# A decoder layer with slot experts: combine weights fetched behind the last expert, two more expert units ahead of the stream

### Which function is being tuned?

```python
def _L0_ffn_ref(x, slot_query, ...):          # H = E = NS = 16, F = 2048, D = 512
    q = jnp.broadcast_to(slot_query, (Bx, NS, D))
    o = q + _mha(q, x, x, d_Wq, d_bq, d_Wk, d_bk, d_Wv, d_bv, d_Wo, d_bo)   # slots look at all tokens
    h = _layernorm(o.reshape(Bx, E, S, D), e_ln_g, e_ln_b)
    u = jax.nn.silu(einsum('besd,edf->besf', h, e_W1) + e_b1)               # one expert per slot
    g = jax.nn.silu(einsum('besd,edf->besf', h, e_Wg) + e_bg)
    y = einsum('besf,efd->besd', u * g, e_W2) + e_b2
    o = o + y.reshape(Bx, NS, D)
    return _mha(x, o, o, c_Wq, c_bq, c_Wk, c_bk, c_Wv, c_bv, c_Wo, c_bo)    # tokens look at the slots
x = _layernorm(x + _L0_ffn_ref(x, ...))
```

### Which lines change?

Five units of expert 1 are fetched ahead instead of three. The two new ones come in halves of 1.05 MB, into the four places that the combine matrices had. The combine matrices follow the last expert's units in the queue, and the last quarter of the last unit comes in two parts with semaphores of their own. The experts' biases come in two transfers in all, where GpSimd fetched two small ones for each expert. In the slots' chain, the sums of the earlier tiles are divided ahead, so that the last tile's are multiplied and added in one operation; the first sequence's attention products go ahead of the last tile's; the value bias is multiplied in ahead; two copies are divided between ScalarE and VectorE. Combining is in the same block as the experts, so the stages' ends all lie behind it. Its first two scores come ahead of the products that make `vo`.

```diff
-EXTRA = 3
+EXTRA = 5
+HALF = UNIT // 2
...
+def fetch_half(sp, io, dst, arrived, e, unit, j):
+    kind, half = unit // 2, unit % 2
+    if kind < 2:
+        src = (io["e_W1"], io["e_Wg"])[kind].rearrange("e (p k) f -> e p (k f)", p=P)[e, :, half * UNIT + j * HALF:half * UNIT + (j + 1) * HALF]
+    else:
+        src = io["e_W2"].rearrange("e (q p s) n -> e q p (s n)", q=4, p=P)[e, 2 * half + j, :, :]
+    sp.dma_start(dst, src).then_inc(arrived, 16)
...
-            slots["keep_busy"](pe, 8)
+            slots["output_bias"](pe)
             turn_x2(pe, LAST, 1)
             turn_slots(pe, LAST - 1)
             slot_scores(pe, LAST, 1)
             weigh_tokens(pe, LAST - 1, 0)
-            slots["keep_busy"](pe, 6)
+            slots["attend"](pe, 0, (0, 1))
             turn_slots(pe, LAST)
             weigh_tokens(pe, LAST, 1)
-            slots["keep_busy"](pe, 10)
+            slots["attend"](pe, 0, (2, 3))
             slots["turn_tokens"](pe, 1)
             slots["multiply"](pe)
+            combine["start"](pe, slots)
+            combine["multiply"](pe)
...
+                if at_end(t):
+                    scale_rows(act, t - 1, 1 - u, half - 1 + u)
...
-                scale_rows(act, t, u, half)
+                if not (isinstance(t, int) and t == LAST - 1):
+                    scale_rows(act, t, u, half)
...
+            slots["divide_earlier"](dve, last_alpha)
             for m in range(SM):
-                add_token(dve, LAST, 1, m)
-                dve.wait_ge(s["z_added"], 2 * LAST + m + 1)
-                slots["divide_tokens"](dve, 1, m)
+                dve.wait_ge(s["z_done"], 2 * LAST + m + 1)
+                slots["add_last"](dve, m, (TOK, TO)[m][:])
+            slots["take_last_tokens"](dve)
...
+            if final and half == 1:
+                for i in range(4):
+                    down(weights, 2, i)
+                for part in range(2):
+                    pe.wait_ge(last_in[part], 16)
+                    for i in (2 * part, 2 * part + 1):
+                        last = down(weights, 3, i)
...
     def stream(sp):
-        sp.wait_ge(s["zn_turned"], BATCH * SM)
-        combine_weights(cwo, io["c_Wo"], "(k p) n -> p k n")
-        sp.wait_ge(s["ao_done"], 1)
-        combine_weights(cwk, io["c_Wk"], "(p k) n -> p k n")
-        combine_weights(cwv, io["c_Wv"], "(p k) n -> p k n")
-        sp.wait_ge(s["wo_done"], 1)
-        combine_weights(cwqT, io["c_WqT"], "(k p) n -> p k n")
+        sp.wait_ge(s["slots_pe"], ZN_TURNED)
+        fetch_half(sp, io, extra[4][0], extra_in[4], 1, 4, 0)
+        sp.wait_ge(s["slots_pe"], AO_DONE)
+        fetch_half(sp, io, extra[3][0], extra_in[3], 1, 3, 0)
+        fetch_half(sp, io, extra[4][1], extra_in[4], 1, 4, 1)
+        sp.wait_ge(s["slots_pe"], WO_DONE)
+        fetch_half(sp, io, extra[3][1], extra_in[3], 1, 3, 1)
...
         experts(sp, step)
+        combine_weights(cwk, io["c_Wk"], "(p k) n -> p k n", s["kv_w_in"])
+        combine_weights(cwv, io["c_Wv"], "(p k) n -> p k n", s["kv_w_in"])
+        combine_weights(cwqT, io["c_WqT"], "(k p) n -> p k n", s["cwq_in"])
         sp.wait_ge(unit_used[slot_of(0, EXPERTS - 1)], EXPERTS - 1)
         fetch_turned(sp, io, hold, 0, 0)
+        combine_weights(cwo, io["c_Wo"], "(k p) n -> p k n", s["cwo_in"])
         fetch_turned(sp, io, hold, 1, 1)
         fetch_tokens(sp, io, hold, 0, 0)
...
+    def divide_earlier(dve, alpha):
+        nc.vector.tensor_tensor(keep[:], alpha[:], rsum[:, 1, :], ALU.mult).then_inc(s["shares_done"], 1)
+        dve.wait_ge(s["shares_done"], 1)
+        for m in range(SM):
+            z = hold["z"][:, 1, m, :]
+            nc.vector.tensor_scalar(z, z, keep[:, m:m + 1], None, ALU.mult).then_inc(s["shares_done"], 1)
+
+    def add_last(dve, m, products):
+        z = hold["z"][:, 1, m, :]
+        dve.wait_ge(s["shares_done"], m + 2)
+        nc.vector.scalar_tensor_tensor(z, products, rsum[:, 1, m:m + 1], z, ALU.mult, ALU.add).then_inc(s["zn_done"], 1)
...
+    def start(pe, slots):
+        m2_out, kb_out, vbd_done = slots["counts"]
+        pe.wait_ge(slots["tail_act"], m2_out)
+        score(pe, 0, 0, 0, 0)
+        pe.wait_ge(slots["tail_dve"], vbd_done)
+        score(pe, 1, 1, 0, 0)
+        slots["value_outputs"](pe)
+        turn(pe, 0, 0)
+        pe.wait_ge(slots["vo_out"], BATCH * SM)
```

More of the change, by code:

```diff
@@ L857, in tokens_stage, with cross_rows @@
         first = mixer_parts(nc, io, hold, mt)
-        with Stage(nc, "crs") as st, Stage(nc, "exp") as et:
+        with Stage(nc, "crs") as st, Stage(nc, "exp") as et, Stage(nc, "cmb") as ct:
             slots = expert_parts(nc, io, hold, ring, ring_in, et)
-            cross_rows(nc, io, hold, ring, ring_in, st, first, slots)
-def cross_rows(nc, io, hold, ring, ring_in, st, first, slots):
+            combine = combine_parts(nc, io, hold, ct)
+            cross_rows(nc, io, hold, ring, ring_in, st, first, slots, combine)
+def cross_rows(nc, io, hold, ring, ring_in, st, first, slots, combine):
     wq, wo, qbias = hold["q_w"], hold["o_w"], hold["qbias"]
@@ L1222, in _ @@
             slots["fetch_extra"](sp, 2)
+            sp.wait_ge(s["res_done"], TILES)
+            slots["fetch_biases"](sp)
             store_x2(sp, LAST, 1)
@@ L1225, in _ @@
             slots["stream"](sp)
+            combine["feed"](sp)
         @block.tensor
@@ L1340, in _ @@
             slots["activate"](act)
+            combine["activate"](act)
         @block.vector
@@ L1434, in _ @@
             tiles(pool, step)
+            slots["spread_bias"](pool)
             pool.wait_ge(s["o_done"], TILES)
@@ L1440, in _ @@
                 pool.wait_ge(x2T_stored[u], 16 * TILES // 2)
-            slots["biases"](pool)
+            slots["clear"](pool)
+            combine["shift"](pool)
 def expert_parts(nc, io, hold, ring, ring_in, st):
     dwv, dwo, space = hold["dwv"], hold["dwo"], hold["space"]
-    extra = [space[:, at:at + UNIT] for at in (A_AT, B_AT, C_AT)]
     d = Place(space, D_AT, hold["rows_at"])
     znT = d.sb([P, KC, BATCH, SROWS])
+    extra = [[space[:, at + j * HALF:at + (j + 1) * HALF] for j in range(2)] for at in (A_AT, B_AT, C_AT)]
+    extra.append([w[:].rearrange("p k n -> p (k n)") for w in (dwv, dwo)])
+    extra.append([hold["z"][:].rearrange("p b m d -> p (b m d)"), znT[:].rearrange("p k b r -> p (k b r)")])
     up = d.sb([P, FQ])
@@ L1466, in expert_parts @@
     cbqb = d.sb([P, GROUPS, P])
-    bias = [d.sb([P, 2, FQ]) for i in range(2)]
     hold["kb2"] = d.sb([P, BATCH, GROUPS, HG * SLOTS])
@@ L1511, in unit_of @@
         if isinstance(e, int) and e == 1 and unit < EXTRA:
-            pe.wait_ge(extra_in[unit], 16)
-            return extra[unit][:]
+            pe.wait_ge(extra_in[unit], 16 if unit < 3 else 2 * 16)
+            return extra[unit]
         pe.wait_ge(ring_in[slot_of(unit, e)], 16 * (uses(unit, e) + 1))
-        return ring[:, slot_of(unit, e), :]
+        return [ring[:, slot_of(unit, e), j * HALF:(j + 1) * HALF] for j in range(2)]
     def release(last, e, unit):
@@ L1528, in expert @@
     def expert(pe, e, u, half):
+        first = isinstance(e, int) and e == 0
+        final = isinstance(e, int) and e == EXPERTS - 1
         pe.wait_ge(s["hm_done"], e + 1)
@@ L1541, in expert @@
                     release(last, e, 2 * w + k // 2)
-            if w == 0:
-                pe.wait_ge(bias_in[u], 32 * (half + 1))
+            if w == 0 and first:
+                pe.wait_ge(s["rows_in"], 4 * 16)
             for q in range(4):
-                last = nc.tensor.matmul(bank[w][q * ROWS:(q + 1) * ROWS, :], pm[u][:, q, :], bias[u][:, w, :], start=False, stop=True)
+                last = nc.tensor.matmul(bank[w][q * ROWS:(q + 1) * ROWS, :], pm[u][0:4 * EXPERTS, q, :], bias[0:4 * EXPERTS, w, :], start=False, stop=True)
             last.then_inc(s["up_done"], 1)
+        if final:
+            keep_busy(pe, 6, 4)
         pe.wait_ge(s["gu_done"], e + 1)
@@ L1551, in expert, with down @@
         last.then_inc(s["gu_turned"], 1)
+        if final:
+            keep_busy(pe, 4, 4)
         pe.wait_ge(s["guT_done"], e + 1)
-        first = isinstance(e, int) and e == 0
-        final = isinstance(e, int) and e == EXPERTS - 1
+        def down(weights, q, i):
+            return nc.tensor.matmul(bank[3][q * ROWS:(q + 1) * ROWS, :], guT[:, i, q * ROWS:(q + 1) * ROWS], weights[q % 2][:, i * D:(i + 1) * D],
+                                    start=first and i == 0, stop=final and i == 3, skip_group_check=True)
         for half in range(2):
             weights = unit_of(pe, e, 4 + half)
[L1557 to L1562, removed]
+            if final and half == 1:
[5 more added lines that the diff above has]
+                        last = down(weights, 3, i)
+            else:
+                for i in range(4):
+                    for j in range(2):
+                        last = down(weights, 2 * half + j, i)
             release(last, e, 4 + half)
@@ L1653, in constants, with clear @@
```

(204 more changed lines are left out.)

389 lines of the change are left out of this document (126 added, 263 removed).

### What does the profiler show before the change?

How to read it: one execution, slowest core, us unless ns; L and a number is a source line. 1 busy time by engine, 2 the same in 40 slices (tenths; PEclk the granted TensorE clock), 3 DMA queues, 4 the chain that set the end, 5 groups by cost and what they waited for, 6 DMA issues and landing times. The chain is left out here.

```text
span 1571.8 us, 26619 instructions
## 1 busy us (share of the span) xinstructions
PE 1376.2 (88%) x10011; PEld 866.8 (55%) x10011; DVE 803.4 (51%) x2195; ACT 449.4 (29%) x938; POOL 235.4 (15%) x214
## 2 busy tenths in 40 slices
PE   6899999999999999999999989856666666678996
PEld 3777777777677777777777755211111111126663
DVE  0646676767777676767676753000000000004997
ACT  2434434334144444444444431000000000002332
POOL 1111111011022121212222221000000000001221
PEclk9899999999999999999999999998988998889998
DMA  9342233122211421153111156999999999972663
GB/s 355 122 147 80 69 95 95 53 82 81 81 56 61 158 105 58 43 192 125 47 53 47 47 210 265 415 426 424 427 426 423 426 427 424 426 298 68 201 201 134
DMA packets 75259, 309.28 MB, mean 197 GB/s; under 512 B 9692, under 2 KB 14940, under 8 KB 57513
## 3 DMA queue, kind: packets, MB, share of 16 engines
q1 hardware_dynamic: 71720, 293.23, 48.5%
q10 hardware_dynamic: 2432, 14.68, 2.7%
q0 software_dynamic: 1024, 0.27, 0.1%
HBM read 274.33 MB, written 33.82 MB: 196 GB/s over the span
## 5 line engine op out<-in xcount | busy, mean ns | idle before, releaser
L1538 PE MATMUL mix_scores<-all_ring,all_space 128*32 128x512 f32 x976 | 146.0, 709 | 102.1 <-DMA all_ring<-in_e_W 53.9
L1574 DVE TENSOR_TENSOR all_space<-all_space 128x512 f32<-128x512 f32 x16 | 11.1, 694 | 396.6 <-ACT all_space L1583 396.6
L175 PE MATMUL mix_bank<-all_ring,all_space 128*128 128x256 f32 x672 | 156.8, 387 | 2.1 <-POOL all_ring L1419 2.1
L1538 PEld LDWEIGHTS mix_scores<-all_ring,all_space 128*32 128x32 f32 x976 | 29.9, 118 | 205.2 <-DMA all_ring<-in_e_Wg 79.2
L175 PEld LDWEIGHTS mix_bank<-all_ring,all_space 128*128 128x128 f32 x672 | 126.6, 192 | 28.6 <-issue 9.0
L1583 ACT ACTIVATE all_space<-mix_scores 128x512 f32<-128x512 f32 x32 | 19.1, 597 | 428.7 <-PE mix_scores L1545 428.7
L1151 POOL TENSOR_TENSOR all_space<-all_space 128x1232 f32<-128x1232 f32 x32 | 72.2, 2257 | 396.4 <-DVE all_space L1113 396.4
L1560 PE MATMUL mix_scores<-all_ring,all_space 128*32 128x512 f32 x512 | 114.6, 657 | 15.7 <-DVE all_space L1577 12.6
L930 PE MATMUL mix_bank<-all_space 128*128 128x128 f32 x1024 | 119.8, 275 | 0.0
L969 PE MATMUL mix_bank<-all_space 128*128 128x512 f32 x256 | 117.6, 603 | 0.8 <-ACT all_space L1034 0.8
L930 PEld LDWEIGHTS mix_bank<-all_space 128*128 128x128 f32 x1024 | 116.9, 192 | 0.7 <-issue 0.5
(11 more groups left out here) (282 smaller groups left out, 2292.0 us busy)
## 6 DMA issues: line engine op xcount, KB each, us to landing
all_ring<-in_e_W SPq DMA_DIRECT2D x58, 2048.0 KB, 26.3
all_ring<-in_e_Wg SPq DMA_DIRECT2D x29, 2048.0 KB, 27.3
all_ring<-in_xT SPq DMA_DIRECT2D x8, 1024.0 KB, 7.7
all_ring<-scratch_rates SPq DMA_DIRECT2D x64, 128.0 KB, 4.2
all_z<-in_x SPq DMA_DIRECT2D x16, 512.0 KB, 4.5
all_space<-scratch_x SPq DMA_DIRECT2D x32, 256.0 KB, 2.8
scratch_x<-all_space SPq DMA_DIRECT2D x32, 256.0 KB, 2.0
scratch_x2T<-all_space SPq DMA_DIRECT2D x32, 256.0 KB, 2.0
```

What stands on the lines that cost most here:

```text
L175: last = nc.tensor.matmul(bank[:, i * BT:(i + 1) * BT], hold["win"][:, k, m * P:(m + 1) * P], hold["xT"][b % 2][:, k, :], start=(k == 0), ...
L1538: last = nc.tensor.matmul(bank[w][q * ROWS:(q + 1) * ROWS, :], hm[u][:, k, :], weights[:, at:at + FQ], start=(k == 0), stop=False)
```

### How fast was the old version?

| | |
|---|---|
| time of three runs | 1572.14, 1575.49, 1576.46 us |
| median | 1575.49 us |
| profiled execution, its own time | 1573.41 us |
| its span | 1571.8 us |
| TensorE busy | 1376.2 us (88%) |
| VectorE busy | 803.4 us (51%) |
| ScalarE busy | 449.4 us (29%) |
| GpSimd busy | 235.4 us (15%) |

### Did it help?

Run time went down by 1.1%.

The changed kernel takes 1558.67 us in the median of four runs (1556.61 to 1559.06); the kernel before took 1574.9 us beside it (1572.14 to 1576.46). The ratio is 0.9893, with a 95% interval of 0.988 to 0.9905: 16.2 us less. The profiled execution took 1559.06 us, with a span of 1557.3 us (before 1573.41 and 1571.8).

The account below looks back on a forecast made before the run. The experts wait for weights with transfer engines full at 426 GB/s, so the stream's start, bytes and tail set the time. Savings of 9.9 + 4 + 2 + 3 = 19 us give 1556 us, range 1548 to 1566.

Parts of the forecast that it names:

- the sum of 19 us: Whole kernel: 9.9 us of stream bytes, 4 of earlier start, 2 of tail and 3 of joined block saved, giving 1556 us.
- The start of the stream: Slots' chain ahead of the first expert, which began at 964.39: shorter attention products, split additions and add-and-divide save 4 us.
- The stream's bytes: Expert weight stream: two units of 2.1 MB fetched ahead leave it 4.2 MB less at 426 GB/s, saving 9.9 us.
- The tail behind the last weights: From last expert weights to combine products, 11 us before: last unit comes in parts, key and value matrices behind, saving 2 us.
- The joined block: Combining after the experts: scores need only the query product, ready 4 us earlier; stage exits move to the end; net 3 us.
- The way to slower: Matrices behind the last unit delay combining 9.9 us, chain gains nothing, exits add 3.2 us: about 1579 us; slower 0.02.

### Why the time was forecast rightly, and which terms were not

The main cause of the 16.2 us is the stream of expert weights: it starts 4.8 us earlier and takes 13.5 us less (419.3 us instead of 432.8 from the first expert product to the last gate products). Of these 13.5 us some 6.4 are the two units that are fetched ahead, and the rest is the thirty-two small bias transfers that are gone, which the forecast had left out. The two traces, in us from the start of the span (these two executions differ by 14.4 us, the medians by 16.2):

| | before | after | gained so far |
|---|---|---|---|
| first expert product | 964.39 | 959.63 | 4.8 |
| last gate products of the last expert | 1397.21 | 1378.93 | 18.3 |
| key products | 1414.14 | 1395.21 | 18.9 |
| bias scores' copy, last step before the scores | 1423.23 | 1407.53 | 15.7 |
| first score | 1430.70 | 1407.33 | 23.4 |
| first output addition | 1447.33 | 1428.04 | 19.3 |
| last normalised rows | 1566.11 | 1548.84 | 17.3 |
| end of the span | 1571.8 | 1557.3 | 14.5 |

**The time, 1556 us in a range of 1548 to 1566: right.** The median is 1558.67. The reading that the experts wait for weights and that the stream's start and length set the end was right. That the sum of 19 us came so near is in part luck: the bytes, the tail and the joined block were put too large by some 3.5, 1.4 and 2 us, and TensorE's clock, which took some back, was not in it; the biases, not in it either, were worth 6 to 7 us of the stream and made up for these.

**The start of the stream, 4 us: the size right, the reasons only in part.** It is 4.8 us by the trace, and the first fetch into the ring moves by the same (966.38 to 961.61 us). I had counted 1.9 us for half of the attention products going ahead; they gave nothing, since the same 32 instructions, at half the width, still take 3.79 us after 3.81. The additions split over two engines gave their 0.6 us (products to the next products 4.55 us after 5.16). The rest came earlier: 1.3 us are there already in the last tiles, where TensorE's instructions are the same in both kernels, so no run shows that they come from the change; 1.6 us come where TensorE no longer waits for ScalarE (1.53 us before), which I had not named. What the last tile's add-and-divide gave is not separated from this, and no run took the chain back alone.

**The stream's bytes, 9.9 us: the mechanism right, the size too large.** I had divided the 4.2 MB that the stream no longer carries by its 426 GB/s. With three units ahead instead of five the stream took 6.4 us longer and the kernel 1565.66 us. The 4.2 MB are worth 9.9 us, but a hole of 3.5 us opens at 990 us (277 GB/s instead of 426 for 10 us): TensorE then works from five buffers outside the ring and frees only one inside it. The step that failed was to divide bytes by the rate without asking whether the queue keeps buffers to fill.

**The biases, nothing: this term was missing, and it is as large.** The kernel before fetched 8 KB of biases twice for each expert through GpSimd. The sum had nothing for their 0.27 MB. With these transfers alone replaced by two in all, the stream of the kernel before took 7.3 us less and the kernel 3.9 us less; put back into the changed kernel, with nothing reading them, they made the stream 6.2 us longer and the time 4.1 us (2.7 by the ratios). So the 13.5 us by which the stream shrank are 6.4 from the units and 6 to 7 from the biases, and the two add up. The sign was in the rows that I had quoted: in the stretch from 1400 to 1410 us the transfers had a share of 0.35, and I read that as all engines stopping at 1403.5. By the rate they were fifteen engines that stopped at about 1404 and one that went on to 1410 at 26 GB/s.

**The tail behind the last weights, 2 us: too large.** Gate weights to key products gains 0.6 us (18.3 to 18.9). My 11 us between the last weights and the key products were in truth 7: TensorE still waited for the last weights at 1407.19, and the key products ran at 1414.14. The forecast that the matrices behind the last unit would not be waited for held: the key products waited 0.38 us, and for VectorE.

**The joined block, net 3 us: too large; no gain shows in the time.** With combining in a block of its own again the kernel took 1559.63 us (ratio 0.9892 against 0.9893, known to about 4.4 us). Up to the first output addition the join gains about 4 us (20.5 against 24.5 us from the bias scores' copy), and the exits of the stages give back 2.7 at the end (6.9 us behind the last rows against 4.2), so 1.3 us are left. I had also taken an addition for `vo` at 1426.83 for the query product, and so counted 4 us between it and the first score at 1430.70; the last step that the score needs was done at 1423.84, 6.9 us ahead of it. The first score does come 23.4 us earlier, but that is not a gain that lasts: the third score waits for the products and additions that make `vo` (TensorE idle 2.18 us at 1420.81, for VectorE), so the first output is only 19.3 us earlier.

**The clock, not in the sum, takes some 5 us back in these rows of the profiled execution.** The granted clock of the changed kernel, by stretch of 2 us:

```profile
1392.00:1394.00 2.00, 1.63 (x8) 1.44 (x8) 0.69 (x1) 0.00 (x0) 0.99 (x2) 1.00 1.00 383
1394.00:1396.00 2.00, 1.62 (x8) 0.92 (x12) 0.29 (x1) 0.00 (x0) 0.00 (x0) 0.74 1.05 389
1396.00:1398.00 2.00, 2.00 (x16) 0.39 (x8) 0.00 (x0) 0.60 (x1) 0.00 (x0) 0.50 1.04 384
```

The column before the last two is the granted clock: 0.50 is 1.2 GHz of 2.4. It falls inside the key and value products, after a stretch in which TensorE was busy throughout (12.00 of the 12 us from 1380 to 1392, at 1.00), where in the kernel before these ran at full clock. Key and value products take 1.6 us more and query products 1.6, and the gain at the bias scores' copy is 3.2 us smaller than at the key products; the last output products cost another 1.5 (5.18 us after 3.70). These are sizes read from rows at either level, and not a balance: the kernel before lost clock in other rows (its first scores took 8.58 us, after the change 7.13). Nor does the busy stretch alone explain the fall: with the small transfers put back, the changed kernel had one like it (13.97 of the 14 us from 1388 to 1402), and its key and query products ran at full clock all the same (1.06 and 3.81 us). Why the clock fell stays open.

**The way to slower, that the combine matrices hold the tail up by their 9.9 us: did not come about**, as the key products show.

### What carries over to other kernels?

When a stream is bound by transfers, look at how its last microseconds fall off: a rate of one sixteenth at the end, as the 26 GB/s here, is the sign of one engine that lags, and here the whole stream was 6 to 7 us late with it. Small transfers that run beside a full stream are then to be priced by this lag and not by their bytes. And buffers that are filled ahead outside a ring save their bytes only as long as the ring itself has something free to fill while they are used; a gain at the first step behind a barrier is to be followed to the step that repeats.

### What was not expected of the hardware?

Thirty-two transfers of 8 KB, 1024 packets in all, make the stream some 6 to 7 us late over 440 us, and what is left at its end runs at the rate of one of sixteen transfer engines. In a 20 us stretch of the kernel before, 64 of these packets take 0.4% of sixteen engines' time:

```profile
q0 software_dynamic: 64, 0.02, 0.4%
```

That is 1.3 us for one expert and about 20 us for sixteen, which shared evenly would be 1.3 us on each engine. So the lag is either an uneven share or a cost that the packets' own time does not hold; the trace does not name the engines, and which of the two it is stays open.

The Trainium skill, "DMA: Bandwidth & Descriptors", section "Latency and other measured facts", says that engines 7 and 15 are usually slower, and gives as its best guess that fetching descriptors for software-made (GpSimd) transfers crowds their ports. The runs here agree in so far as the lag comes with thirty-two such transfers (24 to 26 GB/s at the end) and is gone where two larger ones take their place, and where there are none; whether it is one of those two engines no run here shows.
